# Layer 2 of an eight-stage network on one core: scales and offsets of two normalisations folded into weights, the residuals' share moved to POOL

## The chip, the core and the metric

One Trainium2 chip; the program runs on 1 of its cores. The metric is the device time of one execution in microseconds (us), the median of several. The engines are named as in the profile: PE (TensorE matmul), PEld (TensorE weight load), DVE (VectorE), ACT (ScalarE), POOL (GpSimd), SP (SyncE, which here only issues DMAs).

## What is computed

A stream x of 8 sequences by 256 tokens by 128 channels goes through four layers, each an attention block and a feed-forward block. The change lies in the attention block of layer 2, which holds three normalisations of its own. Cut to what matters:

```python
def _ln(x, g, b):
    m = x.mean(-1, keepdims=True)
    v = jnp.mean((x - m) ** 2, axis=-1, keepdims=True)
    return (x - m) / jnp.sqrt(v + 1e-05) * g + b
...
sa = jnp.einsum('bnm,bmc->bnc', attn, v) @ sa_out_w.T + sa_out_b   # attn is the identity
x = _ln(tgt + sa, ln1_g, ln1_b)
...
qh = (x @ wq.T + bq).reshape(Bx, N, H, d).transpose(0, 2, 1, 3)    # H = 8 heads, d = 16
...
ca = ca @ mha_out_w.T + mha_out_b                                  # attention over the context
x = _ln(x + ca, ln2_g, ln2_b)
ff = jax.nn.relu(x @ lin1_w.T + lin1_b) @ lin2_w.T + lin2_b
return _ln(x + ff, ln3_g, ln3_b)
```

The g and b of each normalisation are vectors of 128 channels. Call n1 and n2 the normalised streams without them: the first `x` is n1*g1 + b1, the second n2*g2 + b2. Each is used twice: as the input of a matrix product (query projection, first feed-forward weights) and as the residual that a later sum adds to.

## The kernel before

All tensors stand in SBUF with 128 partitions; tokens are on the partitions (16 tiles `t` of 128 tokens, two to a sequence b), channels along the free dimension, and a tile is transposed on PE where a product needs channels on the partitions. A program is a row of stages. Within a stage each engine has its own list of instructions, in order, tied to the others by semaphores that are counted; there is no scheduler. Between stages all engines meet at a barrier. `Order.mark` and `Order.settle` let an engine wait for its own earlier writes.

The stages of layer 2:

- `stage_self_attention` (L1541). `norm_and_transpose` normalises x. The main block multiplies by one 128x128 matrix `sa` (PE L1594), adds a bias (DVE L1574) and computes mean and variance (DVE, `ln_stats`, L285 to L289) for four groups of four tiles; POOL makes 1/sqrt (L296, L298) a group at a time. DVE then subtracts the mean and scales, one instruction a tile (`normalise`, L1537), and the channel vectors g1, b1 are applied by `gain`, a multiply and an add of 128x512 (L1530, L1532): groups 0 and 1 on POOL, groups 2 and 3 on DVE behind all its normalising. The result is `k.y`. ACT meanwhile clears the six stack tiles of the next stage (L1706).
- `stage_attention_8` (L2258, `stage_cross_attention` with 8 heads). `turned` transposes k.y on PE (L2130), `queries` and `keys` project (PE L2146, L2152; DVE L1926, L1934 add the bias), values are made in the first step. The main loop has steps s = 0 to 9 of eight heads h: the scores of sequence s (PE L2227), their row maxima on DVE (L2021), for s-1 the scores again, the exponentials (ACT L2109) and the product with the values (PE L2175), for s-2 the division and output projection (DVE L1964, L1966, PE L2188 to L2196). In each half of a step DVE splits the maxima into three bf16 parts in four small instructions (`new_parts`, L1949 to L1955), PE transposes them (L2166), DVE copies them out (`maxima_rows`, L1959) and ACT issues two DMAs (L2078) that put them into the stack rows which the second scores need. `next_stats(s-3)` and `next_normalised(s-4)` prepare the next stage's input `rf_xn` on DVE at h = 2 and h = 4; the latter is two normalising instructions (L1988) and a `gain` of 128x256 with g2, b2 (L1530, L1532). Three of its eight come after the last scores: one in step 9, two behind the loop.
- POOL in the same stage: for each sequence b the copy of the values (L1896), the addition of the output bias to the residual in k.y (L1900, 128x256), for b below 4 a `split` of later queries and keys (L1866, L1868), for b of 4 and more the 1/sqrt of sequence b-4 (L296, L298).
- `stage_relu_ffn` (L1599). POOL first adds the second bias to all four groups of the residual (L1619, 128x512) and then, a group at a time, serves 1/sqrt and the last gain; PE runs first weights (L1674), second weights (L1680); ACT the relu (L1652); DVE adds the residual (L1635).

The order around the change is thus the written one:

```python
if h == HB - 2 and 0 <= s - 3 < B:
    next_stats(s - 3)
if h == HB and 0 <= s - 4 < B:
    next_normalised(s - 4)
```

All weights are loaded by `load_later` (L240), a list of DMAs that SP issues behind the first stage.

## Time and profile before

| what | us |
|---|---|
| median of 3 runs | 1394.49 (1394.23 to 1397.87) |
| the profiled execution's own time | 1393.21 |
| its span on the core | 1391.1 |
| busy: PE, DVE, ACT, POOL | 1110.1, 1008.3, 655.6, 648.2 |
| mean granted TensorE clock | 0.904 of full |
| `stage_self_attention`, main block | 706.0 to 725.8 |
| `stage_attention_8` | 726.1 to 864.5 |
| `stage_relu_ffn` | 865.0 to 909.9 |

A row of the timeline gives the start, the duration, the engine, the line, the operation with the tiles written and read, their shapes and the number of merged instructions; in brackets how long the engine sat idle before it and what ended that. "PEq" or "DVEq" is an engine's sequencer, "issue" a wait for nothing that the profile shows. A row of windows gives the stretch, its length, the busy time of each engine with its instructions, the granted clock of TensorE (1.00 is 2.4 GHz, 0.50 is 1.2 GHz), the DMA share and GB/s.

### The profile page before, as it was taken

The page shows a single profiled execution, that of the slowest core. Times are in us where ns is not written, and L with a number is a line of the kernel's source. Part 1 is how long each engine was busy: PE and PEld are TensorE (multiplying, and loading weights), DVE is VectorE, ACT ScalarE, POOL GpSimd, SP SyncE. Part 2 cuts the span into 40 slices and gives each one's busy share as a digit, 9 for nine tenths or more (in the row PEclk, how much of TensorE's full clock was granted, in tenths as well). Part 3 has the DMA queues.
Part 4 walks back from the last instruction along what each step waited for, and adds up shares of the span by engine and source line. Part 5 has one row for each costly group of instructions (what it writes and reads, how often), then busy time and mean ns, then how long its engine had stood idle before and what let it go on. Part 6 is the DMA issues. An engine that isn't in the chain of part 4 may idle for free. (4 is left out here: it accounts for less than half of the span.)

```text
span 1391.1 us, 20654 instructions
## 1 busy us (share of the span) xinstructions
PE 1110.1 (80%) x6674; PEld 813.2 (58%) x6674; DVE 1008.3 (72%) x2670; ACT 655.6 (47%) x1496; POOL 648.2 (47%) x802
## 2 busy tenths in 40 slices
PE   3783479999999789999836666835888868899997
PEld 3561256777776567888724433523554456688886
DVE  3547746677667579999876675365788559999987
ACT  1334646666666253444333543324565654344543
POOL 1211026677777587666542212442121168466664
PEclk9886779999999979999967998966999969899999
DMA  5160000000000001111105420015553011111112
GB/s 148 38 237 1 15 17 1 1 1 2 1 2 1 1 18 51 46 46 53 38 29 169 124 81 2 1 33 142 126 123 55 3 61 61 38 31 46 39 35 64
DMA packets 50973, 68.92 MB, mean 50 GB/s; under 512 B 8963, under 2 KB 33360, under 8 KB 50055
## 3 DMA queue, kind: packets, MB, share of 16 engines
q1 hardware_dynamic: 49527, 67.36, 16.9%
q8 instruction: 53, 0.87, 0.3%
q10 hardware_dynamic: 1344, 0.30, 0.1%
q14 instruction: 49, 0.40, 0.1%
HBM read 53.17 MB, written 14.17 MB: 48 GB/s over the span
## 5 line engine op out<-in xcount | busy, mean ns | idle before, releaser
L1268 POOL CAST e_h_high<-e_h 128x512 fp32r<-128x512 f32 x288 | 256.0, 919 | 134.0 <-ACT e_h L1439 131.2
L1334 DVE TENSOR_TENSOR e_h_low<-e_h,e_h_high 128x512 fp32r<-128x512 f32 x288 | 252.3, 933 | 21.3 <-POOL e_h_high L1268 13.4
L1439 ACT ACTIVATE e_h<-bank,w_L_b 128x512 f32<-128x512 f32 x160 | 108.6, 690 | 116.2 <-PE bank L1463 116.1
L2109 ACT ACTIVATE L_prob<-bank 128x512 f32<-128x512 f32 x192 | 111.1, 601 | 90.2 <-PE bank L2243 69.6
L2021 DVE TENSOR_REDUCE L_nmax<-bank 128x2 f32<-128x512 f32 x192 | 125.1, 678 | 32.7 <-PE bank L2227 32.3
L1061 ACT ACTIVATE ca_prob<-ca_sm,ca_mx 128x128 f32<-128x128 f32 (+1 forms) x256 | 113.6, 448 | 59.7 <-DVE ca_mx L974 59.6
L912 POOL TENSOR_SCALAR ca_prob<-ca_prob,ca_rden 128x128 f32<-128x128 f32 x128 | 78.2, 611 | 101.1 <-DVE ca_rden L984 101.1
L1439 ACT ACTIVATE e_h<-bank 128x512 f32<-128x512 f32 x128 | 76.4, 599 | 100.5 <-PE bank L1463 93.2
L913 POOL TENSOR_SCALAR ca_prob<-ca_prob,ca_rden 128x256 f32<-128x256 f32 x128 | 119.1, 930 | 0.0
L1461 PE MATMUL bank<-e_x_high,e_first_high 128*128 128x512 f32 x288 | 116.0, 403 | 2.4 <-ACT e_h L1439 2.4
L1462 PE MATMUL bank<-e_x_low,e_first_high 128*128 128x512 f32 x288 | 115.5, 401 | 0.0
L1463 PE MATMUL bank<-e_x_high,e_first_low 128*128 128x512 f32 x288 | 115.0, 399 | 0.0
L1474 PE MATMUL bank<-e_h_high,e_second_low 128*128 128x512 f32 x288 | 112.9, 392 | 0.0
L1475 PE MATMUL bank<-e_h_high,e_second_high 128*128 128x512 f32 x288 | 112.2, 389 | 0.0
L970 DVE CUSTOM_DVE_ANT_0 ca_sm<-bank,ca_bar 128x128 f32<-128x128 f32 (+1 forms) x256 | 75.7, 351 | 26.3 <-PE bank L1129 26.3
L1478 PE MATMUL bank<-e_h_low,e_second_high 128*128 128x512 f32 x288 | 80.8, 399 | 13.1 <-DVE e_h_low L1334 13.0
L2227 PE MATMUL bank<-L_ks,L_qs 128*128 128x256 bf16 x384 | 77.5, 290 | 11.0 <-DMA L_ks<-L_rows_of_pairs 7.7
L2243 PE MATMUL bank<-L_qs,L_ks 128*128 128x256 bf16 x384 | 75.5, 282 | 12.9 <-DMA L_qs<-L_nT_b 5.3
L980 DVE COPY ca_pT<-bank 128x768 f32<-128x768 f32 x64 | 61.1, 955 | 20.3 <-PE bank L1140 20.1
L1478 PEld LDWEIGHTS bank<-e_h_low,e_second_high 128*128 128x128 f32 x288 | 54.4, 189 | 28.3 <-DVE e_h_low L1334 17.5
L2175 PE MATMUL bank<-L_prob,L_val 128*32 128x256 f32 x768 | 52.9, 394 | 22.4 <-ACT L_prob L2109 22.4
L1461 PEld LDWEIGHTS bank<-e_x_high,e_first_high 128*128 128x128 f32 x288 | 56.2, 195 | 15.1 <-issue 3.4
(354 smaller groups left out, 2406.5 us busy)
## 6 DMA issues: line engine op xcount, KB each, us to landing
e_gate_row<-e_gate_rows SPq DMA_DIRECT2D x64, 256.0 KB, 3.0
L_rows_of_pairs<-L_parts SPq DMA_DIRECT2D x96, 128.0 KB, 1.9
L_qs<-L_rows_of_pairs SPq DMA_DIRECT2D x16, 384.0 KB, 5.1
L_ks<-L_rows_of_pairs SPq DMA_DIRECT2D x16, 384.0 KB, 6.8
e_raw<-in_L_W SPq DMA_DIRECT2D x20, 256.0 KB, 3.0
e_raw<-in_L_up_w SPq DMA_DIRECT2D x8, 256.0 KB, 6.4
e_raw<-in_L_down_w SPq DMA_DIRECT2D x8, 256.0 KB, 6.6
L_ctxT<-in_ctxT SPq DMA_DIRECT2D x2, 768.0 KB, 4.7
```

Source lines behind the costliest of these rows:

```text
L913: ins = nc.gpsimd.tensor_scalar(prob[r][:, o, P:3 * P], prob[r][:, o, P:3 * P], rden[r][:, o, 1:2], None, ALU.mult)
L1061: ins = nc.scalar.activation(prob[r][:, o, a:b], sm[u % NSM][:, o, a:b], ACT.Exp, bias=mx[r][:, o, j:j + 1], scale=1.0, accum_out=den[r][: ...
L1268: nc.gpsimd.tensor_copy(h_high[n % 2][:, c, :], h[n % 2][:, c, :]).then_inc(high_r, 1)
L1334: nc.vector.tensor_tensor(h_low[n % 2][:, c, :], h[n % 2][:, c, :], as_f32(h_high[n % 2][:, c, :]), ALU.subtract).then_inc(low_r, 1)
L1439: nc.scalar.activation(h[n % 2][:, c, :], k.bank[UPS[(4 * n + c) % NU]][:], act_fn, bias=w["L3_b1"][:, u:u + 1] if bias else 0.0).then_inc ...
L1461: nc.tensor.matmul(hidden, high, x_high[kind][:, i % 2, :], start=True, stop=False)
L1462: nc.tensor.matmul(hidden, high, x_low[kind][:, i % 2, :], start=False, stop=False)
L1463: nc.tensor.matmul(hidden, low, x_high[kind][:, i % 2, :], start=False, stop=True).then_inc(up_ps, 1)
L1474: nc.tensor.matmul(out, low, h_high[n % 2][:, c, :], start=(c == 0), stop=False)
L1475: nc.tensor.matmul(out, high, h_high[n % 2][:, c, :], start=False, stop=False)
L1478: ins = nc.tensor.matmul(out, second_high[:, e, c * P:(c + 1) * P], h_low[n % 2][:, c, :], start=False, stop=(c == 3))
L2021: nc.vector.tensor_reduce(nmax[s % 2][:, 2 * h:2 * h + 2], k.bank[BS[(s * H + h) % 3]][:].rearrange("p (t l) -> p t l", t=2), AX.X, ALU.ma ...
```

## The change

The vectors are left out where the streams are normalised: k.y becomes n1 and `rf_xn` becomes n2. `stage_self_attention` prepares folded weights: ACT scales the query weights and the first feed-forward weights by g (a new 128x4 input `L2_cols` has g1, b1, g2, b2 as columns), PE multiplies the unscaled weights by b1 and b2 (five products of one column), DVE adds these to the biases, and POOL adds b1 to the output bias and b2 to the second bias. The residuals get their g on POOL: a multiplication is put ahead of L1900 for each of the eight sequences and ahead of L1619 for each of the four groups, with a wait between multiply and add. The transposes and products that take n1 and n2 stand where they stood.

```diff
@@ -1544,6 +1544,8 @@
 
     nc, w, T = k.nc, k.w, 4
     k.y = k.sb("y_stream", [P, NT, P], F32, k.layer2)
+    w["L2_wq_g"], w["L2_bq_g"] = k.sb("w_L2_wq_g", [P, P], F32, k.layer2), k.sb("w_L2_bq_g", [P, 1], F32, k.layer2)
+    w["L2_lin1T_g"], w["L2_lin1b_g"] = k.sb("w_L2_lin1T_g", [P, 512], F32, k.layer2), k.sb("w_L2_lin1b_g", [P, 4], F32, k.layer2)
     normed_ahead(k, "rf", k.layer2)
     stacks(k, "L2", 99, 8 * L, 3, k.layer2)
     groups = [slice(j * T, (j + 1) * T) for j in range(NT // T)]
@@ -1553,7 +1555,9 @@
         norm_and_transpose(k, xnT, k.x)
         t, six, two, rstd = sb("t", [P, NT, P]), sb("six", [P, NT, 6]), sb("two", [P, NT, 2]), sb("rstd", [P, NT])
         stats, rs, n0 = k.norms(NT // T)
-        pe_r, t_r = k.sem("sa_pe"), k.sem("sa_t")
+        pe_r, through = k.sem("sa_pe"), k.sem("sa_through")
+        gain1, gain2 = w["L2_cols"][:, 0:1], w["L2_cols"][:, 2:3]
+        offset1, offset2 = w["L2_cols"][:, 1:2], w["L2_cols"][:, 3:4]
         with nc.Block() as block:
             @block.gpsimd
             def _(pool):
@@ -1561,10 +1565,9 @@
                 for j, g in enumerate(groups):
                     pool.wait_ge(stats, n0 + j + 1)
                     rstd_on_pool(k, order, two[:, g, 1], rstd[:, g], T).then_inc(rs, 1)
-                for j in (0, 1):
-                    pool.wait_ge(t_r, j + 1)
-                    order.mark(gain(nc.gpsimd, order, t[:, groups[j], :], w["L2_vecs"][:, 1, :], w["L2_vecs"][:, 2, :], k.y[:, groups[j], :]))
                 order.close()
+                nc.gpsimd.tensor_tensor(w["L2_bo"][:], w["L2_bo"][:], w["L2_vecs"][:, 2, :], ALU.add)
+                nc.gpsimd.tensor_tensor(w["L2_vecs"][:, 5, :], w["L2_vecs"][:, 5, :], w["L2_vecs"][:, 4, :], ALU.add)
 
             @block.vector
             def _(v):
@@ -1576,17 +1579,18 @@
                     ln_stats(k, order, t[:, g, :], six[:, g, :], two[:, g, :], lambda ins: ins.then_inc(stats, 1))
                 for j, g in enumerate(groups):
                     v.wait_ge(rs, n0 + j + 1)
-                    ins = normalise(nc, t, t, two, rstd, range(g.start, g.stop))
-                    order.mark(ins) if j >= 2 else ins.then_inc(t_r, 1)
-                order.settle()
-                for j in (2, 3):
-                    order.mark(gain(nc.vector, order, t[:, groups[j], :], w["L2_vecs"][:, 1, :], w["L2_vecs"][:, 2, :], k.y[:, groups[j], :]))
+                    normalise(nc, k.y, t, two, rstd, range(g.start, g.stop))
+                v.wait_ge(through, 1)
+                nc.vector.tensor_tensor(w["L2_bq_g"][:], k.bank[4][:, 0:1], w["L2_bq"][:], ALU.add)
+                nc.vector.tensor_tensor(w["L2_lin1b_g"][:], k.bank[4][:, 1:5], w["L2_lin1b"][:], ALU.add)
                 order.close()
 
             @block.scalar
             def _(act):
+                nc.scalar.activation(w["L2_wq_g"][:], w["L2_wq"][:], ACT.Copy, scale=gain1)
                 for at in range(6):
                     clear(k, act, "L2", at % 2, at // 2)
+                nc.scalar.activation(w["L2_lin1T_g"][:], w["L2_lin1T"][:], ACT.Copy, scale=gain2)
 
             @block.tensor
             def _(pe):
@@ -1594,6 +1598,10 @@
                     ins = nc.tensor.matmul(k.bank[t // T][:, t % T * P:(t % T + 1) * P], xnT[:, t, :], w["sa"][:], start=True, stop=True)
                     if t % T == T - 1:
                         ins.then_inc(pe_r, 1)
+                nc.tensor.matmul(k.bank[4][:, 0:1], w["L2_wq"][:], offset1, start=True, stop=True)
+                for c in range(4):
+                    ins = nc.tensor.matmul(k.bank[4][:, c + 1:c + 2], w["L2_lin1T"][:, c * P:(c + 1) * P], offset2, start=True, stop=True)
+                ins.then_inc(through, 1)
 
 
@@ -1616,7 +1624,9 @@
             def _(pool):
                 order = Order(k, pool, "pool")
                 for j, g in enumerate(groups):
-                    nc.gpsimd.tensor_tensor(t[:, g, :], y2[:, g, :], vec(5).unsqueeze(1).to_broadcast([P, T, P]), ALU.add).then_inc(t_r, 1)
+                    order.mark(nc.gpsimd.tensor_tensor(t[:, g, :], y2[:, g, :], vec(3).unsqueeze(1).to_broadcast([P, T, P]), ALU.mult))
+                    order.settle()
+                    nc.gpsimd.tensor_tensor(t[:, g, :], t[:, g, :], vec(5).unsqueeze(1).to_broadcast([P, T, P]), ALU.add).then_inc(t_r, 1)
                 for j, g in enumerate(groups):
                     pool.wait_ge(stats, n0 + j + 1)
                     rstd_on_pool(k, order, two[:, g, 1], rstd[:, g], T).then_inc(rs, 1)
@@ -1649,7 +1659,7 @@
-                        nc.scalar.activation(h[j % 2][:, c, :], k.bank[BH[(j * 4 + c) % 3]][:], ACT.Relu, bias=w["L2_lin1b"][:, c:c + 1]).then_inc(h_r, 1)
+                        nc.scalar.activation(h[j % 2][:, c, :], k.bank[BH[(j * 4 + c) % 3]][:], ACT.Relu, bias=w["L2_lin1b_g"][:, c:c + 1]).then_inc(h_r, 1)
@@ -1671,7 +1681,7 @@
-                        mm(k.bank[BH[u % 3]][:], w["L2_lin1T"][:, c * P:(c + 1) * P], yT[j % 2][:], start=True, stop=True).then_inc(h_ps, 1)
+                        mm(k.bank[BH[u % 3]][:], w["L2_lin1T_g"][:, c * P:(c + 1) * P], yT[j % 2][:], start=True, stop=True).then_inc(h_ps, 1)
@@ -1768,7 +1778,7 @@
-        plain = None if masked else sb("plain", [P, T2, P])[0]
+        wq, bq = (w[f"{tag}_wq"], w[f"{tag}_bq"]) if norm else (w[f"{tag}_wq_g"], w[f"{tag}_bq_g"])
@@ -1897,6 +1907,9 @@
+                    if not norm:
+                        order.mark(nc.gpsimd.tensor_tensor(xs, xs, w["L2_vecs"][:, 1, :].unsqueeze(1).to_broadcast([P, T2, P]), ALU.mult))
+                        order.settle()
@@ -1923,7 +1936,7 @@
-                    ts(qk[b % 2][:, 0:L], bank[:, 0:L], w[f"{tag}_bq"][:, 0:1], None, ALU.add).then_inc(qk_r, 1)
+                    ts(qk[b % 2][:, 0:L], bank[:, 0:L], bq[:, 0:1], None, ALU.add).then_inc(qk_r, 1)
@@ -1981,15 +1994,7 @@
-                    if masked:
-                        normalise(nc, next_xn, stream, ntwo, nboth, range(b * T2, (b + 1) * T2))
-                    else:
-                        for t in range(T2):
-                            ins = ts(plain[:, t, :], stream[:, b * T2 + t, :], ntwo[:, b * T2 + t, 0:1], nrstd[:, b * T2 + t:b * T2 + t + 1], ALU.subtract, ALU.mult)
-                        order.mark(ins)
-                        order.settle()
-                        order.mark(gain(nc.vector, order, plain[:], w["L2_vecs"][:, 3, :], w["L2_vecs"][:, 4, :], next_xn[:, of(b), :]))
-                        order.settle()
+                    normalise(nc, next_xn, stream, ntwo, nboth if masked else nrstd, range(b * T2, (b + 1) * T2))
@@ -2143,7 +2148,7 @@
-                    mm(k.bank[BS[b] if b < 2 else B_MISC][:, 0:L], w[f"{tag}_wq"][:], flat(xT[:, b * T2:(b + 1) * T2, :]), start=True, stop=True).then_inc(proj_ps, 1)
+                    mm(k.bank[BS[b] if b < 2 else B_MISC][:, 0:L], wq[:], flat(xT[:, b * T2:(b + 1) * T2, :]), start=True, stop=True).then_inc(proj_ps, 1)
@@ -2349,6 +2354,7 @@
+    t["L2_cols"] = np.ascontiguousarray(np.stack([a["L2_xattn_" + n] for n in ("ln1_g", "ln1_b", "ln2_g", "ln2_b")], 1))
```

The lists of instructions in order, at three places. DVE at the end of `stage_self_attention`, before (`sa_t` is the stream, `w_L_vecs` holds the vectors, `y_stream` is k.y):

```order
L1537 TENSOR_SCALAR sa_t<-sa_t,sa_two,sa_rstd 128x128 [waits norm_rstd]
L1537 TENSOR_SCALAR sa_t<-sa_t,sa_two,sa_rstd 128x128 x3
L1530 TENSOR_TENSOR sa_t<-sa_t,w_L_vecs 128x512 [waits dve_order]
L1532 TENSOR_TENSOR y_stream<-sa_t,w_L_vecs 128x512 [waits dve_order]
L1530 TENSOR_TENSOR sa_t<-sa_t,w_L_vecs 128x512
L1532 TENSOR_TENSOR y_stream<-sa_t,w_L_vecs 128x512 [waits dve_order]
```

and after the change:

```order
L1537 TENSOR_SCALAR y_stream<-sa_t,sa_two,sa_rstd 128x128 [waits norm_rstd]
L1537 TENSOR_SCALAR y_stream<-sa_t,sa_two,sa_rstd 128x128 x3
L1584 TENSOR_TENSOR w_L_bq_g<-bank,w_L_bq 128x1 [waits sa_through]
L1585 TENSOR_TENSOR w_L_lin1b_g<-bank,w_L_lin1b 128x4
L1561 UNCONDITIONAL_BRANCH
```

Four instructions of 128x512 went, two of a few columns came. DVE in a step of `stage_attention_8` with s of 4 or more, from the division to the copy of the transposed maxima, before:

```order
L1966 TENSOR_TENSOR L_o<-bank,L_rden 128x128 [waits dve_order]
L2021 TENSOR_REDUCE L_nmax<-bank 128x2 [waits L2_s_ps]
L1988 TENSOR_SCALAR L_plain<-y_stream,rf_two,rf_rstd 128x128 [waits norm_rstd]
L1988 TENSOR_SCALAR L_plain<-y_stream,rf_two,rf_rstd 128x128
L1530 TENSOR_TENSOR L_plain<-L_plain,w_L_vecs 128x256 [waits dve_order]
L1532 TENSOR_TENSOR rf_xn<-L_plain,w_L_vecs 128x256 [waits dve_order]
L2021 TENSOR_REDUCE L_nmax<-bank 128x2 [waits L2_s_ps,dve_order]
L1959 COPY L_nT_a<-bank 24x128 [waits L2_nT_ps]
```

and after:

```order
L1979 TENSOR_TENSOR L_o<-bank,L_rden 128x128 [waits dve_order]
L2026 TENSOR_REDUCE L_nmax<-bank 128x2 [waits L2_s_ps]
L1537 TENSOR_SCALAR rf_xn<-y_stream,rf_two,rf_rstd 128x128 [waits norm_rstd]
L1537 TENSOR_SCALAR rf_xn<-y_stream,rf_two,rf_rstd 128x128
L2026 TENSOR_REDUCE L_nmax<-bank 128x2 [waits L2_s_ps]
L1972 COPY L_nT_a<-bank 24x128 [waits L2_nT_ps]
```

The two instructions of 128x256 are gone; the normalising now writes `rf_xn` itself. POOL in the same stage, sequences 0 and 1, before:

```order
L1896 COPY L_val<-L_all_v 128x16x16 [waits L2_val,L2_v]
L1900 TENSOR_TENSOR y_stream<-y_stream,w_L_bo 128x256 [waits L2_xT_ps]
L1866 TENSOR_TENSOR L_rest<-L_qk,L_parts 128x512 [waits L2_qk,L2_part0]
L1868 TENSOR_TENSOR L_parts<-L_rest,L_parts 128x2x256 [waits L2_part1]
L1896 COPY L_val<-L_all_v 128x16x16 [waits L2_v]
```

and after:

```order
L1906 COPY L_val<-L_all_v 128x16x16 [waits L2_val,L2_v]
L1911 TENSOR_TENSOR y_stream<-y_stream,w_L_vecs 128x256 [waits L2_xT_ps]
L1913 TENSOR_TENSOR y_stream<-y_stream,w_L_bo 128x256 [waits pool_order]
L1876 TENSOR_TENSOR L_rest<-L_qk,L_parts 128x512 [waits L2_qk,L2_part0]
L1878 TENSOR_TENSOR L_parts<-L_rest,L_parts 128x2x256 [waits L2_part1]
L1906 COPY L_val<-L_all_v 128x16x16 [waits L2_v]
```

One multiplication more stands ahead of each addition, and the addition waits for it.

## Rows read from the trace of the kernel before

**Rows 1.** The page: busy time, share of the span and instructions of each engine.

```profile
PE 1110.1 (80%) x6674; PEld 813.2 (58%) x6674; DVE 1008.3 (72%) x2670; ACT 655.6 (47%) x1496; POOL 648.2 (47%) x802
```

**Rows 2.** Timeline of DVE, end of `stage_self_attention`: start, duration, engine, line, operation.

```profile
714.83 8.22 DVE L1537 TENSOR_SCALAR sa_t<-sa_t,sa_two,sa_rstd 128x128 f32<-128x128 f32 x16
723.08 0.69 DVE L1530 TENSOR_TENSOR sa_t<-sa_t,w_L_vecs 128x512 f32<-128x512 f32 x1
...
725.13 0.69 DVE L1532 TENSOR_TENSOR y_stream<-sa_t,w_L_vecs 128x512 f32<-128x512 f32 x1
```

**Rows 3.** Timeline of POOL in the same stretch.

```profile
716.25 1.29 POOL L1530 TENSOR_TENSOR sa_t<-sa_t,w_L_vecs 128x512 f32<-128x512 f32 x1
717.62 1.26 POOL L1532 TENSOR_TENSOR y_stream<-sa_t,w_L_vecs 128x512 f32<-128x512 f32 x1
```

**Rows 4.** Timeline: DVE's first normalising, ACT's last clearing, PE's first transpose behind the barrier.

```profile
699.66 4.33 DVE L822 TENSOR_SCALAR nt_xn<-x_stream,nt_two,nt_rstd 128x128 f32<-128x128 f32 x16
...
715.00 1.89 ACT L1706 COPY L_ks<-zero 32x2048 f32<-32x2048 f32 x1
...
726.14 1.09 PE L2130 MATMUL bank<-w_ident,y_stream 128*128 128x128 f32 x4 [16.30 <-PEq L1557]
```

**Rows 5.** Timeline of `stage_attention_8`, second half of step 6.

```profile
830.86 0.37 ACT L2082 COPY L_out<-bank 128x256 f32<-128x256 f32 x1
831.03 0.20 DVE L1959 COPY L_nT_a<-bank 24x128 bf16<-24x128 bf16 x1
...
831.27 1.50 ACTq L2078 DMA_DIRECT2D L_qs<-L_nT_a  x2
```

**Rows 6.** Timeline, the end of `stage_attention_8`.

```profile
861.91 0.70 POOL L298 TENSOR_TENSOR rf_rstd<-rf_rstd,minus_half 128x2 f32<-128x2 f32 x1
...
862.99 0.60 DVE L1988 TENSOR_SCALAR L_plain<-y_stream,rf_two,rf_rstd 128x128 f32<-128x128 f32 x2
...
864.08 0.42 DVE L1532 TENSOR_TENSOR rf_xn<-L_plain,w_L_vecs 128x256 f32<-128x256 f32 x1
```

**Rows 7.** Timeline: POOL and DVE, two places where they overlap, layers 2 and 3.

```profile
757.75 1.15 POOL L1866 TENSOR_TENSOR L_rest<-L_qk,L_parts 128x512 f32<-128x512 f32 x1 [6.60 <-ACT L_parts L2067]
757.87 1.06 DVE L1949 CAST L_nparts<-L_nmax 128x8 bf16<-128x8 f32 x1
...
970.93 0.72 POOL L1900 TENSOR_TENSOR x_stream<-x_stream,w_L_bo 128x256 f32<-128x256 f32 x1
971.05 0.63 DVE L1955 TENSOR_TENSOR L_nparts<-L_nrest,L_nparts 128x16 bf16<-128x16 f32 x1
```

**Rows 8.** Timeline: POOL's addition and DVE's next small instructions in steps 2 and 4.

```profile
774.57 0.72 POOL L1900 TENSOR_TENSOR y_stream<-y_stream,w_L_bo 128x256 f32<-128x256 f32 x1
...
775.39 0.17 DVE L1951 TENSOR_TENSOR L_nrest<-L_nmax,L_nparts 128x8 f32<-128x8 f32 x1
...
800.11 0.72 POOL L1900 TENSOR_TENSOR y_stream<-y_stream,w_L_bo 128x256 f32<-128x256 f32 x1
...
800.99 0.17 DVE L1949 CAST L_nparts<-L_nmax 128x8 bf16<-128x8 f32 x1
...
801.07 0.71 POOL L298 TENSOR_TENSOR rf_rstd<-rf_rstd,minus_half 128x2 f32<-128x2 f32 x1
...
801.39 0.17 DVE L1953 CAST L_nparts<-L_nrest 128x8 bf16<-128x8 f32 x1
```

**Rows 9.** Timeline, the start of `stage_relu_ffn`.

```profile
865.05 4.94 POOL L1619 TENSOR_TENSOR rf_t<-rf_xn,w_L_vecs 128x512 f32<-128x512 f32 x4 [2.44 <-SPq L1614]
...
876.19 0.69 DVE L1635 TENSOR_TENSOR rf_t<-rf_t,bank 128x512 f32<-128x512 f32 x1 [11.68 <-PE bank L1680]
```

**Rows 10.** Windows, steps 6 and 5: busy us of each engine, granted clock, DMA.

```profile
822.68:834.47 11.79, 7.92 (x81) 4.88 (x77) 9.68 (x32) 5.47 (x11) 1.95 (x4) 1.00 0.00 1
809.17:822.68 13.51, 9.68 (x80) 5.51 (x76) 9.86 (x32) 5.57 (x11) 1.96 (x4) 0.82 0.26 67
```

**Rows 11.** Waits of SP's queue while and after the weights are loaded.

```profile
SPq L512 <- PEq L512: 63.5, 1, 63.5
```

More of the change, by code:

```diff
@@ L124, in stage_setup @@
     kept = ["ident", "ident_bf", "L2_vecs"]
-    later = ["L2_bias", "L2_lin1T", "L2_lin1b", "L2_lin2T",
+    later = ["L2_cols", "L2_bias", "L2_lin1T", "L2_lin1b", "L2_lin2T",
              "L2_wq", "L2_wk", "L2_wv", "L2_wo", "L2_bq", "L2_bk", "L2_bv", "L2_bo",
```

## The prediction

> **What bounds the kernel now.** The page comes first: PE is busy 80% of the span and DVE 72% [rows 1]. These are averages over stages that each start at a barrier, and the change touches three stages only, so I read each of them by its timeline and asked which engine closes the stage or, within it, the step.
>
> At the end of `stage_self_attention` it is DVE. It normalises 16 tiles from 714.83 to 723.05, runs two gains of two instructions behind that, and ends at 725.82 [rows 2]. ACT's last clearing has ended at 716.89, and PE starts behind the barrier at 726.14, having sat idle 16.30 us [rows 4]. Everything DVE saves there is saved of the span.
>
> The normalising itself is slow. Sixteen instructions of the same shape take 4.33 us at 699.66 [rows 4], here 8.22 [rows 2]. Beside it POOL runs its four gain instructions of 1.26 to 1.30 us, two pairs, of which the first is shown [rows 3]. So 8.22 - 4.33 = 3.89 us are DVE standing still while POOL works, 0.76 of POOL's 5.1 us.
>
> In the loop of `stage_attention_8` the second half of a step is closed by ACT as much as by DVE. DVE's copy of the transposed maxima ends at 831.03 + 0.20 = 831.23, ACT's own copy, which stands ahead of the DMA issues in its list, at 830.86 + 0.37 = 831.23, and the issues start at 831.27 [rows 5]. They take 1.50 us of ACT's time and the last exponential, the values on PE and the next step come behind them. The same two ends meet within 0.1 us in the three other steps that have a gain before that copy (4, 5 and 7). At the end of the stage DVE alone runs: last gain until 864.08 + 0.42 = 864.50 [rows 6].
>
> At the start of `stage_relu_ffn` PE is the bound: DVE's first instruction waits for it until 876.19, having sat idle 11.68 us [rows 9].
>
> **The change part by part.**
>
> *End of self attention.* DVE starts normalising at 714.83 as before. Unhindered it would end at 714.83 + 4.33 = 719.16. POOL's gains are gone, but two additions of 128x128 stand in their place. Such an instruction is not in the trace; 128x256 takes 0.72 [rows 8] and 128x512 1.26 [rows 3], which on a line gives 0.45, so 0.9 for two. They can block DVE for 0 to 0.9 us; I take the share seen above, 0.76 x 0.9 = 0.7. Normalising ends at 719.85. DVE then has two additions of one and four columns; the nearest row is 0.17 for eight columns [rows 8], so 0.35 together, bounds 0.2 and 0.6 since one reads PSUM. They wait for five one-column products on PE, which is idle from 726.14 - 16.30 = 709.84 [rows 4]. DVE ends at 720.2 and not at 725.82: **-5.6 us** (bounds -5.1 and -6.5). What is late next: ACT gets a scaling of 128x128 ahead of its clearings and one of 128x512 behind. The nearest rows are ACT's copy of 128x256 at 0.37 [rows 5] and DVE's 128x512 at 0.69 [rows 2]; with 0.37 and 0.7 ACT ends at 716.89 + 1.1 = 718.0, 2.2 us ahead of DVE. POOL ends near 717.3. Both cost nothing. If ACT had to load a table for each scaling and took 2 us more, it would still hardly show.
>
> *Gains in the loop.* DVE loses two instructions of 0.42 with their waits, 0.92 us, in each of steps 4 to 8, and again in step 9. I cost this at **0**: in steps 4 to 7 ACT reaches the DMA issues at the same time without it [rows 5], and in steps 8 and 9 DVE waits for PE behind the gain. If ACT's end is a coincidence that moves along, 0.92 is back in four steps, -3.7 us; that end stays for the range.
>
> *Tail.* POOL's last 1/sqrt ends at 861.91 + 0.70 = 862.61 [rows 6]. The last normalising started at 862.99, behind a gain; now it can start at 862.65. It takes 0.60 [rows 6] and has no gain behind it: end 863.25, not 864.50, **-1.25 us**.
>
> *Multiplications on POOL in the loop.* Eight of 128x256, each 0.72 and 0.08 of wait, ahead of the addition. Nobody waits for the residual until two steps later, and POOL's splits behind it sit idle 6.6 us for ACT [rows 7]. What they may cost is DVE's time. The trace has both sides of it: a cast of eight columns took 1.06 us beside a POOL instruction that started 0.12 before it, and an addition of 16 columns took 0.63 beside the very L1900, ending with it [rows 7]; alone they take 0.17 [rows 8]. So such an instruction, if it starts under a POOL tensor instruction, ends when that does. I laid the new pair over DVE's list. Step 2: the addition moves to 775.37 until 776.09, and DVE's L1951 at 775.39 comes under it: 0.55. Step 4: it moves to 800.91 until 801.63, over the cast at 800.99: 0.5 [rows 8]. Steps 0 and 3, in the same way: 0.2 and 0.1. Steps 1, 5, 6, 7: only PSUM reads, nothing. These small instructions are on the path, as PE's transpose waits for them and ACT and the scores come behind. **+1.35 us**, bounds 0 (phases shift and miss) and 8 x 0.72 = 5.8 (every one is hit in full).
>
> *The moved 1/sqrt.* In steps 4 to 7 POOL's L298 comes 0.8 us later. For sequence 0 it ends at 801.78 + 0.8 = 802.6; DVE wants it at 802.7 or, delayed as above, 803.2. No cost.
> A cast at 801.39 took 0.17 under the L298 that runs from 801.07 to 801.78 [rows 8]: that kind of POOL instruction does not hold DVE. The Trainium skill says it more strictly (SBUF - State Buffer, "Who interferes with whom": whichever of VectorE, in a mode of two ports or with two inputs in SBUF, and GpSimd comes first has the shared ports for the whole instruction). By that rule the L298 moved to 801.9 would hold the rest of step 4's small instructions another 0.5 us, and the sum below would be -5.0 and not -5.5.
>
> *Feed-forward.* POOL's first pass was four instructions in 4.94 us [rows 9]; now eight. A multiply with its wait is 1.34 to 1.37 (716.25 to 717.62 [rows 3]), an addition without one 4.94 / 4 = 1.24, so four pairs are 10.4 us. DVE's first instruction comes 876.19 - 865.05 = 11.1 us behind POOL's start, and only needs the first pair. The first 1/sqrt is wanted 2 us later still. Cost 0, with 0.7 us in hand before the two even overlap.
>
> *Loading.* One more small DMA on SP's queue. SP sits idle 63.5 us behind the loads [rows 11]. Cost 0.
>
> **Sum.** -5.6 - 1.25 + 1.35 = **-5.5 us**. The profiled execution took 1393.21, the median is 1394.49, 1.3 above it; against the profile this gives 1387.7, against the median **1389.0**. A measurement of this kernel can tell about 0.3%, 4.2 us, from no change, so the forecast stands 1.3 us beyond that line.
>
> **Rivals.**
>
> *The loop gains too.* If DVE's 0.92 us counts in steps 4 to 7, and POOL's multiplications miss DVE, the sum is -5.6 - 1.25 - 3.7 = -10.5: 1384.0. For it: DVE is the busiest engine of a step, 9.68 of 11.79 us [rows 10]. Against it: the two equal ends in rows 5. Half of it, about -7.5, is more likely than all.
>
> *POOL gives it back.* If each of the eight multiplications delays a DVE instruction on the path by its whole 0.72, the sum is -5.6 - 1.25 + 5.8 = -1.05: 1393.4, no change that can be told. For it: rows 7, and DVE is dense in this stage. Against it: none of the eight additions of layer 2 lengthens a DVE instruction now, most beside reads of PSUM.
> The rule of the Trainium skill quoted above, with "the second one to issue fully blocks" (same page, "Summary: rules for kernel authors"), points this way: by it moving the residual's scale to GpSimd beside a busy VectorE is what one should not do.
>
> *Slower: TensorE's clock.* Step 5 took 13.51 us at a mean granted clock of 0.82, step 6, with the same work, 11.79 at 1.00 [rows 10]: 1.7 us for one stretch at 1.2 GHz. All phases from 720 on shift by some us. If the low stretches fall anew, so that four more steps of layers 2 and 3 hold one, this is +6.9 against -5.5: 1395.9. From four stretches on it decides; to be seen as slower by over 4.2 us takes six. For it: PE idles in every step. Against it: the new kernel idles less, not more, and the other sign is as likely.
>
> *It does not do what it says:* the lists of instructions show that the 20 gain instructions are gone from DVE and four from POOL, so this is left out.
>
> **How the numbers follow.** Forecast as worked out, within 2 us of 1389.0: 0.50. Loop gains, whole or part (1384.0 to 1387.0): 0.18. POOL gives it back in most part (1391.0 to 1394.0): 0.22. Clock, 1394 and up: 0.10. For 8 in 10 I take 1384.0 to 1393.5, which leaves out the clock and the edges. Faster by over 0.3% is below 1390.3: all of the second case, 0.40 of the forecast's 0.50 and little of the rest, 0.61. Slower by over 0.3% is above 1398.7: 0.05. Between: 0.34.
>
> **What would show it.** Right: in the profile after, the 16 normalising instructions into y_stream take 4.3 to 5.3 us and not 8.2; PE's first transpose of y_stream starts 5 to 6 us earlier; the last normalising of rf_xn ends the attention stage 1.2 us earlier; steps 5, 6 and 7 of the loop keep their length at equal clock; a small DVE instruction of step 2 and one of step 4 lasts 0.5 to 0.7. Wrong: steps 4 to 7 each 0.9 shorter (first rival), stretched small instructions in most steps (second), the same work at a lower granted clock (third), or DVE's first addition in `stage_relu_ffn` waiting for POOL.

## The result, and the profile after

| what | before | after |
|---|---|---|
| median of 4 runs, us | 1394.63 (1394.23 to 1397.87) | 1381.97 (1381.47 to 1385.68) |
| profiled execution, us | 1393.21 | 1385.68 |
| its span, us | 1391.1 | 1383.9 |

The ratio is 0.991 (95% interval 0.9896 to 0.9923): faster by about 12.5 us, where 5.5 were forecast and 1384.0 was the low end of the range. The profiled execution after is the slowest of its four, and its span is only 7.2 us shorter. One pair of profiles is therefore not enough here; the last group of experiments comes back to that.

The page's first part, after, beside [rows 1]:

```profile
PE 1112.4 (80%) x6684; PEld 814.9 (59%) x6684; DVE 996.0 (72%) x2652; ACT 656.6 (47%) x1498; POOL 656.6 (47%) x812
```

DVE has lost 12.3 us of work and POOL has gained 8.4, yet the shares of the span barely move. Such a line does not tell which of these microseconds were on the path. The stages do.

**Self attention.** Timeline of the changed kernel, all engines, selected rows:

```profile
715.11 4.46 DVE L1537 TENSOR_SCALAR y_stream<-sa_t,sa_two,sa_rstd 128x128 f32<-128x128 f32 x16
...
716.54 0.48 POOL L1569 TENSOR_TENSOR w_L_bo<-w_L_bo,w_L_vecs 128x128 f32<-128x128 f32 x1
...
717.61 0.72 ACT L1593 ACTIVATE w_L_lin1T_g<-w_L_lin1T,w_L_cols 128x512 f32<-128x512 f32 x1
...
719.49 0.15 DVE L1584 TENSOR_TENSOR w_L_bq_g<-bank,w_L_bq 128x1 f32<-128x1 f32 x1
...
720.01 1.09 PE L2135 MATMUL bank<-w_ident,y_stream 128*128 128x128 f32 x4 [8.88 <-PEq L1561]
```

The sixteen normalising instructions take 4.46 us and not 8.22 [rows 2], the four of the gain are gone, and the two small additions cost 0.15 each. PE starts at 720.01 and not at 726.14 [rows 4]. This kernel was 0.28 us later when it began to normalise (715.11, 714.83 before), so the part itself gave 6.4.

**A step of the attention loop.** The second half of step 6 after the change, ACT, its queue and DVE:

```profile
824.50 0.59 DVE L1537 TENSOR_SCALAR rf_xn<-y_stream,rf_two,rf_rstd 128x128 f32<-128x128 f32 x2
825.01 0.68 DVE L2026 TENSOR_REDUCE L_nmax<-bank 128x2 f32<-128x512 f32 x1
...
825.61 0.20 DVE L1972 COPY L_nT_a<-bank 24x128 bf16<-24x128 bf16 x1
...
825.98 0.60 ACT L2114 ACTIVATE L_prob<-bank 128x512 f32<-128x512 f32 x1
825.99 0.73 ACTq L2083 DMA_DIRECT2D L_qs<-L_nT_a  x1
...
826.48 0.37 ACT L2087 COPY L_out<-bank 128x256 f32<-128x256 f32 x1
```

Here is the error of the forecast. The first DMA issue starts at 825.99, before ACT's copy of L_out at 826.48, although that copy stands ahead of it in ACT's list. The issue comes 0.01 behind the start of the exponential that precedes the copy. So ACT's queue went on to the issue without waiting until the copy was done, and ACT's equal end in [rows 5] held nothing. What the issue there waited for was DVE's copy, which ended 0.04 ahead of it; **gain_later**, below, tests that.

The Trainium skill says the same of VectorE and ScalarE (Perfetto Trace Analysis, "DVE / Act Engine Instruction (TENSOR_ADD, Activation, etc)"): an instruction is pushed into a wait queue, and the sequencer is then ready to fetch the next. The trace agrees for the copy, which is still 0.49 us from its start when the issue behind it begins.

The windows of steps 5, 6 and 7 after, with the columns of [rows 10]:

```profile
804.64:818.30 13.66, 9.89 (x89) 5.73 (x81) 8.98 (x30) 5.68 (x11) 2.68 (x5) 0.88 0.35 97
818.30:829.18 10.88, 7.91 (x80) 4.88 (x77) 8.79 (x30) 5.47 (x11) 2.68 (x5) 1.00 0.01 1
829.18:840.06 10.88, 7.88 (x80) 4.88 (x76) 8.80 (x30) 5.47 (x11) 3.58 (x7) 1.00 0.01 3
```

Step 6 takes 10.88 us and not 11.79 [rows 10], at the same clock of 1.00 and with the same work on PE and ACT: the 0.9 us of the gain is back in full.

Step 7 needs more care. The stretch from DVE's copy of the maxima in step 6 to that in step 7, before and after:

```profile
831.24:843.57 12.33, 9.28 (x76) 5.56 (x76) 9.80 (x33) 5.57 (x11) 2.84 (x6) 0.86 0.01 2
```

```profile
825.81:836.69 10.88, 7.91 (x79) 4.87 (x77) 8.79 (x31) 5.47 (x12) 3.58 (x7) 1.00 0.01 3
```

It is 1.45 us shorter, but the granted clock was 0.86 before and 1.00 after. One kernel below that keeps the gain ahead of the copy, gains_on_dve, took 11.78 at 1.00 for the same stretch, so 0.90 is the gain and 0.55 goes with the clock. In six of the seven profiles that have the gain ahead of the copy, this stretch ran at 0.86 or 0.87 (12.05 to 13.07 us); in all ten that don't, it ran at 1.00 (10.88 or 10.89).

**POOL's multiplications.** POOL and DVE in steps 2 and 4 after the change:

```profile
771.00 0.72 POOL L1913 TENSOR_TENSOR y_stream<-y_stream,w_L_bo 128x256 f32<-128x256 f32 x1
771.02 0.72 DVE L1964 TENSOR_TENSOR L_nrest<-L_nmax,L_nparts 128x8 f32<-128x8 f32 x1
...
798.05 0.72 POOL L1913 TENSOR_TENSOR y_stream<-y_stream,w_L_bo 128x256 f32<-128x256 f32 x1
798.13 0.67 DVE L1962 CAST L_nparts<-L_nmax 128x8 bf16<-128x8 f32 x1
...
799.01 0.71 POOL L298 TENSOR_TENSOR rf_rstd<-rf_rstd,minus_half 128x2 f32<-128x2 f32 x1
799.03 0.19 DVE L1966 CAST L_nparts<-L_nrest 128x8 bf16<-128x8 f32 x1
```

The two stretched instructions that were forecast are there, 0.72 and 0.67 in place of 0.17. Over all steps the excess is 0.07, 0.48, 0.55, 0.12 and 0.50 us in steps 0 to 4, together 1.7. The 0.48 of step 1 was not forecast; in steps 5 to 7 there is none.

**Tail.** The end of the attention stage and the start of the feed-forward, after:

```profile
854.74 0.70 POOL L298 TENSOR_TENSOR rf_rstd<-rf_rstd,minus_half 128x2 f32<-128x2 f32 x1
855.47 0.60 DVE L1537 TENSOR_SCALAR rf_xn<-y_stream,rf_two,rf_rstd 128x128 f32<-128x128 f32 x2 [0.60 <-POOL rf_rstd L298]
856.36 1.28 POOL L1627 TENSOR_TENSOR rf_t<-rf_xn,w_L_vecs 128x512 f32<-128x512 f32 x1 [0.93 <-SPq L1622]
...
868.64 0.69 DVE L1645 TENSOR_TENSOR rf_t<-rf_t,bank 128x512 f32<-128x512 f32 x1 [12.57 <-PE bank L1690]
```

POOL's first instruction of the feed-forward starts 8.7 us earlier than before, 1.5 more than the last addition of the output projection into y_stream on DVE, which came 7.2 us earlier (853.15, before 860.32). The last normalising on DVE ends at 856.07, 8.43 us earlier than the last gain before [rows 6], which is 1.26 more than the last addition, as forecast; the other 0.26 lies between DVE's end and POOL's start. DVE still waits for PE, so POOL's doubled first pass is hidden.

From POOL's start to DVE's first addition it is 12.28 us here and was 11.14 [rows 9]. PE's products with the first weights (eight instructions), before and after:

```profile
866.83:871.47 4.64, 4.64 (x9) 1.82 (x8) 0.00 (x0) 2.06 (x3) 3.16 (x3) 0.79 0.00 0
```

```profile
858.14:863.92 5.78, 5.78 (x9) 2.23 (x8) 0.00 (x0) 2.06 (x3) 5.62 (x5) 0.64 0.00 0
```

They took 1.14 us longer at a granted clock of 0.64 against 0.79, which is all of it. Over all profiles of this study the stretch is 10.8 to 12.3 us with the doubled pass (eight profiles, mean 11.6) and 10.8 to 12.3 without it (nine, mean 11.4).

### The profile page after: what moved, and what is told of

Its sections match the earlier page's. It is cut to its first block and busy times, and to the rows that moved or that the text cites. A ratio compares the mean times of both kernels' runs of the same rounds, so it can differ in the third digit from the quotient of the medians.

```text
span 1383.9 us, 20663 instructions
## 1 busy us (share of the span) xinstructions
PE 1112.4 (80%) x6684; PEld 814.9 (59%) x6684; DVE 996.0 (72%) x2652; ACT 656.6 (47%) x1498; POOL 656.6 (47%) x812
## 5 line engine op out<-in xcount | busy, mean ns | idle before, releaser
L1478 PE MATMUL bank<-e_h_low,e_second_high 128*128 128x512 f32 x288 | 81.1, 400 | 11.6 <-DVE e_h_low L1334 11.5
```

What stands on the lines that cost most here:

```text
L1478: ins = nc.tensor.matmul(out, second_high[:, e, c * P:(c + 1) * P], h_low[n % 2][:, c, :], start=False, stop=(c == 3))
```

## The experiments

The theories: A, the gains of steps 4 to 7 are on the path, since the DMA issue waits for DVE's copy behind them. B, the prediction's costs hold and the rest is chance in stages that the change does not touch. C, each of POOL's multiplications costs DVE its whole length. D, the loop's slack takes them. Each time below is the median, its ratio is to the runs of the kernel before on the same chip, with the 95% interval.

### One half of the change at a time

**after_again** is the changed kernel.

> The changed kernel once more. Its median was 12.5 us under the kernel before, of which its one profile (the slowest of its four executions, 3.7 above their median) shows 7.2. Theory A (the gains of steps 4 to 7 count, about 0.9 to 1.4 us each, so the attention stage holds the miss): offset to before of -6.4 at the start of the attention stage, -8 to -9 or more at its end; a typical execution has a shorter attention stage than the profile had. Theory B (the prediction's costs hold, the rest came by chance of clock and phase in stages that the change doesn't touch): offset of -5 to -6 at the end of the attention stage and what is more behind it. Time 1381 to 1383 by both.

Measured: 1382.79 us, 0.9913 (0.9898 to 0.9927). In its profile the attention stage starts 7.3 us earlier than in the profile before, and DVE's first addition in the feed-forward comes 8.7 us earlier. Another 2.3 us are won behind that, which the first profile after had not.

**first_only** takes the second half of the change back: `next_normalised` has its gain again, `L2_lin1T_g`, `L2_lin1b_g`, the four products that make the latter and the multiplication at L1627 are gone.

```diff
-                    normalise(nc, next_xn, stream, ntwo, nboth if masked else nrstd, ...)
+                        order.mark(gain(nc.vector, order, plain[:], w["L2_vecs"][:, 3, :], ...))
```

> Only the first normalisation folded (k.y = n1, folded query weights, POOL's eight multiplications in the attention stage); the second gain stays in DVE's loop, the feed-forward as before. Theory A: -6.4 at the end of self attention, and +1 to +3 for POOL's multiplications in steps 0 to 3: -3.4 to -5.4 against before, 1389 to 1391. Theory B: -6.4 + 1.35 = -5.0 in the two stages, and chance may add what it likes behind. Rival C (the multiplications cost DVE each time): -6.4 + 5.8, about -0.6.

Measured: 1389.90, 0.9967 (0.9953 to 0.9981), -4.6 us. In its profile steps 6 and 7, taken from DVE's copy of the maxima in one step to that in the next, are 11.77 and 12.25 us long, close to the 11.78 and 12.33 before the change.

**second_only** takes the first half back: the four gains of self attention return, the folded query weights and the multiplication at L1911 go.

> Only the second normalisation folded (rf_xn = n2, folded first feed-forward weights, POOL's multiplication in the feed-forward); self attention with its four gains as before, no multiplication in the attention stage. Theory A: tail -1.5 and steps 4 to 7 each 0.9 to 1.4 shorter, together -5.1 to -7: 1387.6 to 1389.5. Theory B: the tail alone, -1.3 to -1.5: 1393.

Measured: 1390.06, 0.9959 (0.9942 to 0.9976), -5.7 us. Steps 6 and 7, taken in the same way, are both 10.88 us. The halves sum to -10.3, a little less than the whole and within the intervals. C is out: by it first_only would have shown a gain of 0.6 us, and its interval ends at -2.7.

**gains_out_4to7** prices the disputed term by itself. It is the kernel before, and leaves out scale and offset of the second normalisation for four of the eight sequences:

```diff
-                    if masked:
-                        normalise(nc, next_xn, stream, ntwo, nboth, range(b * T2, (b + 1) * T2))
+                    if masked or b < 4:
+                        normalise(nc, next_xn, stream, ntwo, nboth if masked else nrstd, range(b * T2, (b + 1) * T2))
```

> The kernel before, with the gain left out in next_normalised of sequences 0 to 3 alone (steps 4 to 7), so that scale and offset of the second normalisation are missing for them; nothing else is changed. It prices the term that the prediction set at 0. Theory A: -3.7 to -5: 1389.6 to 1391. Theory B: ACT's equal end holds the step: 0, within 1 us of 1394.6, steps 4 to 7 of the same length at equal clock.

Measured: 1390.48, 0.9969 (0.9956 to 0.9982), -4.3 us. Steps 6 and 7 are 10.88 us each again. From DVE's copy of the maxima in step 3 to that in step 7 it is 52.5 us on average in the seven profiles of this study with the gain ahead of the copy (50.5 to 54.2), and 48.2 in the nine without it (46.8 to 49.3). The term that the prediction set at 0 is worth four times 0.9 us at equal clock (an estimate from the issues in steps 4 to 7 and from the equal-clock step 6), and by these means 4.3. The two groups also differ in the mean granted clock of that stretch, 0.90 with the gain and 0.96 without, as step 7 above showed. No run separates how much of the difference between 3.6 and 4.3 is the clock. B falls.

### Is it DVE's work or the place of it?

A kernel in which DVE does all its old work tells whether the gain cost time because DVE is busy or because of what stood behind it.

```diff
-                        if h == HB and 0 <= s - 4 < B:
+                        if h == (HB if masked else HB + 1) and 0 <= s - 4 < B:
                             next_normalised(s - 4)
```

> The kernel before, all of its work kept, but in layer 2's steps the normalising with its gain stands one head later in DVE's list, behind the copy of the transposed maxima and not ahead of it. Theory A1 (the gain cost its 0.9 us because it stood ahead of that copy, for which ACT's issue of the DMAs waits): ACT's issue comes with the start of the exponential ahead of it in steps 4 to 7, not 0.9 later, and most of the 4.3 to 4.9 us comes back that leaving the gains out gave: 1390 to 1392. Theory A2 (a step is as long as DVE's work in it, wherever that stands): steps 4 to 7 keep their length, 1395. Moving all of the normalising off, 1.5 us and not 0.9, it could also give a little more than leaving the gain out.

Measured: 1390.22, 0.9964 (0.9949 to 0.9978), -5.0 us. Step 6 of **gain_later**, ACT, its queue and DVE, and then its window:

```profile
829.84 0.20 DVE L1959 COPY L_nT_a<-bank 24x128 bf16<-24x128 bf16 x1
829.97 0.58 DVE L1988 TENSOR_SCALAR L_plain<-y_stream,rf_two,rf_rstd 128x128 f32<-128x128 f32 x2
...
830.59 0.42 DVE L1530 TENSOR_TENSOR L_plain<-L_plain,w_L_vecs 128x256 f32<-128x256 f32 x1
830.74 0.60 ACT L2109 ACTIVATE L_prob<-bank 128x512 f32<-128x512 f32 x1
830.74 0.73 ACTq L2078 DMA_DIRECT2D L_qs<-L_nT_a  x1
```

```profile
823.05:833.94 10.89, 7.92 (x81) 4.88 (x77) 9.68 (x32) 5.47 (x11) 1.95 (x4) 1.00 0.01 1
```

DVE is busy for 9.68 us of the step, exactly as in [rows 10], but the step is 10.89 long and not 11.79. The issue now starts with the exponential. It was the place, not the amount of DVE's work. One moved line gives the kernel before 5 of the change's 12.5 us.

### What the multiplications on POOL cost

**mult_in_before** puts them into the kernel before, whose residual is then scaled once too often; **no_loop_mult** takes them out of the changed one, whose residual then lacks g1:

```diff
+                    if not norm:
+                        order.mark(nc.gpsimd.tensor_tensor(xs, xs, w["L2_vecs"][:, 1, :].unsqueeze(1).to_broadcast([P, T2, P]), ALU.mult))
+                        order.settle()
```

> The kernel before with POOL's multiplication by the vector g1 put ahead of each addition of the output bias in the attention stage of layer 2, as in the change, and nothing else (the residual is multiplied once too often). Theory A (the stalls seen after the change: 0.07, 0.48, 0.55, 0.12 and 0.50 us, 1.7 in all, each on the path): +1.7, 1396.5 to 1397.5, stretched small instructions in steps 0 to 4 and none in 5 to 7. Rival C (every multiplication costs its 0.72): +5.8, 1401. Rival D (they are absorbed by slack of the loop): 0.

Measured: 1396.10, 1.0003 (0.9992 to 1.0014), so +0.4 us, between -1.1 and +2.0. Its profile shows 1.4 us of stretched instructions.

> The changed kernel without the eight multiplications in the attention stage (the residual stays without g1). Theory A: 1.7 less than the changed kernel, 1380 to 1381.5, the small instructions at 0.17 each. Rival C: 5.8 less, 1377. Rival D: the same time, 1382.5. If steps 1 to 3 are 3 us shorter than in the profile of the changed kernel, it was more than the stalls.

Measured in four runs: 1380.29, 0.9885 (0.9868 to 0.9901), 1.4 to 2.5 us below the three medians of the changed kernel (1381.68 to 1382.79) and 2.2 below by the means. The two disagree on the size and overlap in their intervals. Doubling the work asks for the sign once more. **two_mults** adds a second multiplication beside each, into a tile of its own.

```diff
+                        order.mark(nc.gpsimd.tensor_tensor(spare[:], xs, w["L2_vecs"][:, 1, :].unsqueeze(1).to_broadcast([P, T2, P]), ALU.mult))
                         order.mark(nc.gpsimd.tensor_tensor(xs, xs, w["L2_vecs"][:, 1, :].unsqueeze(1).to_broadcast([P, T2, P]), ALU.mult))
```

**after_third** is the changed kernel beside it.

> The changed kernel, as the measure for the two kernels behind it, on one chip with them: 1382 to 1383.

> The changed kernel with a second multiplication of 128x256 on POOL beside each of the eight in the attention stage, into a tile that nobody reads. Alone in the kernel before the eight cost +0.4 us (-1.1 to +2.0), though the profile shows 1.4 us of stretched instructions. Theory A (each stretched small instruction of DVE is paid in full): another 1.4 to 3 us on top of the changed kernel, 1384 to 1386. Rival D (the loop's slack takes them): within 1 us of the changed kernel. Rival C (each costs its 0.72): +5.8, 1388.

Measured on one chip: the changed kernel 1381.68 (0.9909, 0.9892 to 0.9926), two_mults 1384.34 (0.992, 0.9906 to 0.9934). Small instructions in the steps are stretched by 1.9 us more than after the change. One of them, in step 1:

```profile
756.08 0.73 POOL L1913 TENSOR_TENSOR y_stream<-y_stream,w_L_vecs 128x256 f32<-128x256 f32 x1
756.08 0.74 DVE L1964 CAST L_nparts<-L_nmax 128x8 bf16<-128x8 f32 x1
```

The difference of the medians is 2.7 us, that of the means 1.8 (two_mults against all 15 executions of the changed kernel: 1.7), the sum of the stretches 1.9. The intervals of the two ratios overlap. In the changed kernel this fits a stretched instruction that is paid about in full, some 1.7 us for the eight. In the kernel before, only 0.4 us of 1.4 showed, less than A's 1.7, and no run says why. C's 5.8 is excluded by mult_in_before, whose interval ends at +2.0; D fits that kernel, and by the medians neither of the other two.

**mult_at_start** is a version meant to be better. `rf_xn` is free until step 4, POOL idle at the start of the stage:

```diff
+                if not norm:
+                    for t in (slice(j * T, (j + 1) * T) for j in range(NT // T)):
+                        ins = nc.gpsimd.tensor_tensor(next_xn[:, t, :], stream[:, t, :], w["L2_vecs"][:, 1, :].unsqueeze(1).to_broadcast([P, T, P]), ALU.mult)
+                    order.mark(ins)
+                    order.settle()
...
-                    nc.gpsimd.tensor_tensor(xs, xs, w[f"{tag}_bo"][:]...
+                    nc.gpsimd.tensor_tensor(xs, xs if norm else next_xn[:, of(b), :], w[f"{tag}_bo"][:]...
```

> The changed kernel, with the multiplication of the residual done by POOL at the start of the attention stage, four instructions of 128x512 from y_stream into rf_xn, which nobody uses until step 4; each sequence's addition then reads rf_xn and writes y_stream. POOL is idle there for 13 us and DVE has only instructions that read PSUM for the first 5 of them. Theory A: the stalls of 1.7 us go and nothing takes their place: 1380 to 1381.5, as without the multiplications. Rival: the four, about 5 us from the stage's start, run into DVE's rests of 128x512 and cost there what they gave: 1382.5. Slower than the changed kernel only if POOL's splits of sequences 2 and 3 come late, which have 6 us in hand.

Measured: 1381.45, 0.9896 (0.9879 to 0.9912).

> The version with the multiplications at the stage's start once more, now on one chip with the changed kernel. Theory A: 1.4 to 1.7 us less than that. Rival D: the same within 1 us.

Measured: 1381.25, 0.9899 (0.9883 to 0.9916). Its POOL row, from the second profile:

```profile
718.87 4.94 POOL L1900 TENSOR_TENSOR rf_xn<-y_stream,w_L_vecs 128x512 f32<-128x512 f32 x4
```

No small instruction of the steps is stretched any more except the one beside the split, which the kernel before has too [rows 7]. Against the changed kernel on the same chip (1381.68) its median is only 0.4 us lower, which is what D forecast and not the 1.4 to 1.7 of A. The means say otherwise: 1380.8 over its 9 executions, 1382.7 over 15 of the changed kernel, uncertain by about 0.6 and 0.4, so faster by 1.9 with an uncertainty of 0.8. It has the lowest times of the versions that compute everything, but A and D are not told apart by it.

### The 3.9 us of standing still

**gains_on_dve** is the kernel before with all four gains on DVE.

```diff
-                for j in (0, 1):
-                    pool.wait_ge(t_r, j + 1)
-                    order.mark(gain(nc.gpsimd, order, t[:, groups[j], :], ...))
...
-                for j in (2, 3):
+                for j in range(4):
```

> The kernel before with all four gains of self attention on DVE and none on POOL. Theory A (POOL's four instructions hold DVE for 3.8 us of its normalising, against the 2.8 us of DVE's time that they save): the 16 normalising instructions take 4.4 and not 8.2 us, four more of 0.69 follow, and the stage ends 1.0 us earlier than before: -1.0, 1394. Rival (they are slow in themselves, as they write where they read or for some other reason): 8.2 stays, and the stage ends 2.8 us later: 1398.

Measured: 1394.25, 0.9989 (0.9978 to 0.9999). DVE in its self attention:

```profile
713.14 4.16 DVE L1537 TENSOR_SCALAR sa_t<-sa_t,sa_two,sa_rstd 128x128 f32<-128x128 f32 x16
717.34 0.69 DVE L1530 TENSOR_TENSOR sa_t<-sa_t,w_L_vecs 128x512 f32<-128x512 f32 x1
```

Without POOL's gains beside it the same sixteen instructions, which still write where they read, take 4.16 us, so the rival falls. PE's first transpose comes 9.9 us behind the first of them, 11.3 before: POOL's help cost 1.4 us more than it gave.

### Where the last microseconds are

Terms read from the traces, -6.4, -3.6, -1.5 and +1.7, make -9.8; the executions lie 12.8 apart (mean of 112 of the kernel before 1395.45, of 15 after 1382.7). The next three kernels are about the difference. **before_again** and **before_third** are the kernel before; **before_with_cols** loads the new input and does nothing with it:

```diff
-    later = ["L2_bias", "L2_lin1T", ...
+    later = ["L2_cols", "L2_bias", "L2_lin1T", ...
```

> The kernel before once more, for its profile. The terms read from traces give -9.8 us; the means of the executions lie 12.9 apart. Theory E (the profiled execution that the prediction was read from was a fast one, 2.3 us under its mean, through stretches that no change touches): this profile reaches the attention stage of layer 2 later, 727 and not 726.1, or loses the 2 us behind it, with self attention at 18.9 us and steps 6 and 7 at 11.8 again. Theory F (the change also speeds other stages): this profile looks like the first, and the other profiles of the changed kernel are faster outside the three stages.

> As before_again, a third profile of the kernel before, for the spread of the stages that the change doesn't touch: 1395 to 1396.

> The kernel before with only the new input of 128x4 loaded, at its new place at the head of the later weights, used by nobody. It is the one part of the change that comes ahead of self attention. Theory E: no change, 1395 to 1396. Theory G (the shifted loads change something in the first layers; the kernels with the new input reached layer 2's first normalising at 698.7 on average, those without it at 699.7): 1394 to 1395.

Measured: 1395.32 (0.9999, 0.9986 to 1.0012), 1394.96 (1.0, 0.9988 to 1.0012) and 1394.89 (0.9999, 0.9989 to 1.001). The new input alone changes nothing that can be told (interval -1.5 to +1.4 us). That is too wide to exclude the 1 us of theory G by time, but its profile reached layer 2's first normalising at 700.60, not at 698.7, which speaks against G. The window from the first transpose of y_stream to DVE's first addition in the feed-forward, for the first profile of the kernel before, the second, and the changed kernel, each in a fence:

```profile
726.14:876.19 150.05, 101.02 (x739) 62.53 (x740) 91.65 (x282) 60.16 (x115) 35.32 (x52) 0.85 0.31 94
```

```profile
726.09:879.39 153.30, 104.95 (x739) 64.31 (x740) 91.92 (x283) 60.24 (x115) 35.24 (x52) 0.82 0.31 92
```

```profile
720.01:868.64 148.63, 102.53 (x739) 63.48 (x740) 86.42 (x266) 60.07 (x115) 46.22 (x64) 0.85 0.31 95
```

The same program takes 150.05 us at a granted clock of 0.85, a mean of stretches at 2.4 and at 1.2 GHz, and 153.30 at 0.82. The third profile (152.3 at 0.83) and that of before_with_cols (153.2) lie with the second, the three of the changed kernel at 148.6 to 148.8 (once shown). The execution that the prediction was read from went through this stage 2 to 3 us faster than the three others of the same work. Against the mean of all four, 152.2, this window gives 3.5 us, and not the 1.4 of the two first profiles. That is E, in the second of the two ways that it named: the attention stage began at 726.09 again, and the time was lost behind that. Step 6, from copy to copy, took 11.78 us again, but step 7 took 13.06, at a clock of 0.87.

The terms make about the same (-3.6 - 1.5 + 1.7 = -3.4), but in part by luck. The attention stage alone, up to POOL's first instruction of the feed-forward, went from 140.7 us (mean of four) to 136.6 (mean of three), 4.1 us, which is what the terms make with 4.3 for the gains. The opening of the feed-forward was 0.6 us longer after, at the low clock shown above.

With self attention the window's 3.5 us make -9.9. Some 1.5 us more lie behind that addition, but only in two of the three profiles after (-2.3, -2.6, +0.3), in work that both kernels share. The four profiles of no_loop_mult, two_mults and mult_at_start take 514.3 to 515.0 us for this rest, like the four of the same work before (514.6 to 515.4), so it does not come with the change each time. What makes it is open. So is the last 1 us. One candidate for both was not tried by itself: the mean granted clock over a whole execution is 0.905 in the 15 of the changed kernel and 0.901 in the 112 of the kernel before.

## Why the prediction was wrong

*End of self attention, -5.6:* right in mechanism, 0.8 short. The 0.7 us of stall that it charged for POOL's two additions of 128x128 came to 0.1 or 0.3 (4.46 against 4.33 [rows 4], or against the 4.16 of gains_on_dve). ACT's scalings took 0.40 and 0.72, were over before DVE, and no table was loaded.

*Gains in the loop, 0:* the step that failed, and about half of the miss of 7 us. Steps 4 to 7 gave 0.9 us each at equal clock, 3.6 in all. The argument was that two engines ended together, so neither was the bound alone. It took the end of ACT's copy for something that the issue waits for. The trace of before held the answer in its steps without a gain. Step 1, ACT and its queue:

```profile
767.80 0.60 ACT L2109 ACTIVATE L_prob<-bank 128x512 f32<-128x512 f32 x1 [0.95 <-PE bank L2243]
767.80 0.73 ACTq L2078 DMA_DIRECT2D L_qs<-L_nT_a  x1
768.29 0.37 ACT L2082 COPY L_out<-bank 128x256 f32<-128x256 f32 x1
```

and step 6, the exponential ahead of the copy in [rows 5]:

```profile
830.37 0.60 ACT L2109 ACTIVATE L_prob<-bank 128x512 f32<-128x512 f32 x1
```

In steps 1 to 3 the issue starts with the exponential; in steps 4 to 7 it comes 0.83, 0.90, 0.90 and 0.90 us behind it, each time 0.04 behind DVE's copy. These four numbers, 3.5 in all, are what an issue that waits for DVE's copy loses to the gain. Taking the work away (gains_out_4to7) and moving it behind the copy (gain_later) both gave them back. The first rival named this outcome with its price of 3.7 and got 0.18, but its reason was DVE's load of 9.68 us in the step, and gain_later had that same load in 10.89 us.

*Tail, -1.25:* right on DVE (1.26); with the 0.26 us between DVE's end and POOL's start it came to -1.5.

*Multiplications, +1.35:* 1.7 in the profile, with step 1's 0.48 missed; the direct measurements, +0.4 and 2.2, lie on both sides of it. The moved 1/sqrt: 0, as in the sum; the cast beside it took 0.19 (799.03). The rule of the Trainium skill quoted there, by which that POOL instruction would have cost another 0.5, did not come true in this row, while it fits the rows at 771.02 and 798.13.

*Feed-forward and loading, 0:* nothing that the runs can tell from 0.

*Sum.* -5.5 - 3.6 (gains) - 0.8 (self attention) - 0.25 (tail) + 0.35 (multiplications) = -9.8. The forecast corrected so would have been 1384.7, inside its range. The remaining 3 us to the measured 12.5 to 12.8 are not explained by any term of the prediction: up to 0.7 is what the gains gave beyond 3.6, with the higher clock beside it, 1.5 lies behind the feed-forward in two profiles of three, and the rest is open. That the two first profiles differ by only 7.2 us has another reason: the execution profiled before lay 2.2 us under the mean of its kernel, the one profiled after 3.0 above. The base of the forecast, the median of three runs, lay itself 1.0 under the mean of 112.

*The rivals.* POOL gives it back: excluded. TensorE's clock as a loss: not seen; its mean is if anything higher, and in step 7 the clock added to the gain. As a source of spread it was taken too small: one stage of the same program differed by 3.2 us between two profiles, and a range built from one profile did not hold that.

## What to carry to other kernels

When two engines seem to end a step together, don't call it a tie: look in the same trace for a step in which one of them lacks its extra work, and see when the next instruction starts there. In these traces a DMA issue of ACT did not wait for the end of the ACT instruction ahead of it (825.99 against 826.48). And before removing work from a busy engine, ask whether it stands ahead of something that others wait for; moving it one place may give as much as deleting it.

## What was not expected of the hardware

A DMA issue on ACT's queue began 0.49 us before an engine instruction ahead of it in the list (825.99 and 826.48). POOL's additions of 128x128, 0.48 and 0.45 us long, lengthened sixteen DVE instructions beside them by 0.1 to 0.3 us together, while its four of 128x512, 5.1 us long, lengthened the same sixteen by 3.9 to 4.1 (8.22 against 4.33 and 4.16). Single executions of one program span 1390.9 to 1400.5 us (112 of the kernel before); the quarter of them with the lowest mean clock (0.896 to 0.899) averages 1396.7, the quarter with the highest (0.902 to 0.909) 1393.8.
